# A tile's values padded from 198 to 256 places in a masked-matmul graph-attention kernel, a five-deep mask ring in place of six, and eight compares moved between VectorE and ScalarE

## The chip, the core and the metric

The kernel runs on one core of a Trainium2 chip. TensorE (PE) multiplies, its weight loads (PEld) overlap the multiplications; VectorE (DVE) and ScalarE (ACT) do elementwise work; GpSimd (POOL) does a few small things; SyncE (SP) issues the DMAs. The metric is the device time of one execution in microseconds. Before: 1782.24 us, the median of three runs (1779.88 to 1790.67).

## What is computed

A graph-attention layer over 8192 nodes with 4 heads of 32 values, added to its input and layer-normalised:

```python
A_tilde = A + jnp.eye(n, dtype=A.dtype)
mask = A_tilde > 0
Wh = (H @ W.T).reshape(n, HEADS, D_K)
score_l = jnp.einsum('nhd,hd->nh', Wh, a_l)
score_r = jnp.einsum('nhd,hd->nh', Wh, a_r)
e = score_l[:, :, None] + score_r.T[None, :, :]
e = jnp.where(e >= 0, e, NEG_SLOPE * e)
e = jnp.where(mask[:, None, :], e, -jnp.inf)
alpha = jax.nn.softmax(e, axis=2)
out = jnp.einsum('nhm,mhd->nhd', alpha, Wh).reshape(n, OUT_DIM)
x = _layernorm(x + jax.nn.elu(out))
```

The leaky ReLU makes exp(e) one of two products of a factor of the row and a factor of the column: one where score_l + score_r >= 0 (branch 0), the other elsewhere (branch 1). So the softmax sums are two 0/1-masked matrix products per head, over values that carry the column's factor.

## The kernel before

The 8192 rows are four chunks of 2048. There are 16 passes of 32 steps. Passes 0 to 3 are "narrow": half of chunk 0 (1024 rows) and two heads each. Passes 4 to 15 are "wide": a whole chunk and one head; passes 4, 8 and 12 are the first of a chunk. A step takes two tiles of 128 columns (i = 0, 1). For each step:

- `compare` makes the sign mask `bmask` (fp8) from the row scores `lrow`, on ScalarE (L505) or on VectorE (L706). `on_vector(q)` says how many of a step's compares VectorE makes; there are two in a wide step and four half-size ones in a narrow step. ScalarE compares AH = 3 steps ahead (it does step q + 3 in its loop of step q), VectorE two ahead.
- `mask_b` (VectorE, L725) ands the sign mask with the adjacency bits in `acache`: the mask of branch 0, in place. `mask_c` (VectorE, L730) makes branch 1's mask in `cmask`.
- TensorE (L414) does 32 matmuls with `bmask` as weights (the b half), and 32 with `cmask` (the c half), 99 bf16 values moving in each: three parts of 33 (a value is the sum of three bf16 numbers). `half_done` counts finished b halves, `mm_done` whole steps.

The values of a head are made in passes 0 and 1 in `vt` (three parts, by ScalarE at L477 and VectorE at L651 and L656), used from there, and stored to `v_scratch` in DRAM. From pass 2 on, each step loads two tiles of them into the ring `vring` (4 slots, `load_v`, L258 for a narrow and L260 for a wide step). A tile has VW = 198 values: branch 0's 99, then branch 1's 99. So in a slot the four operands of a wide step start at bytes 0 (i = 0, branch 0), 396 (i = 1, branch 0), 198 (i = 0, branch 1) and 594 (i = 1, branch 1).

The rings set who waits. `bmask` has BR = 6 buffers: a compare of step q waits until the b half of step q - BR is done. `cmask` has CR = 3.

```python
wait(act, half_done, q - BR + 1)
wait(act, c_ready, q - BR + 1)
```

The adjacency comes in blocks of 2 MB (`abuf`, two DMAs each). TensorE turns and packs one (`turn_block`, L383, 32 matmuls into the one PSUM bank `trp`) at the start of the step that the table `TURNED` gives; ScalarE empties it into `acache` (`evacuate`, L474) two steps later for blocks 16 to 63 (turned every 2 or 3 steps, from step 32 to 144) and three steps later for the rest (every 3 or 4 steps), each time behind that loop's compare. The next turn waits for that.

At a pass's first step VectorE reduces the sums of the last pass out of PSUM (L736, `take_first_sums` waits for the last b half), and over the next steps weighs and adds them; where a chunk is done, passes 4, 8 and 12 (and 2) also do its statistics at steps 8 and 9 (L826) and ScalarE its normalisation at steps 13 to 20 (L516).

Of the kernel before, what the change touches and what calls it, by code (L numbers as in the profile page):

```python
# [6 lines left out]
def gat_kernel(nc, x, adj, W, a_l, a_r, out):  # L7
    fp32, bf16, fp8, i16, i32 = mybir.dt.float32, mybir.dt.bfloat16, mybir.dt.float8e4, mybir.dt.int16, mybir.dt.int32
    ALU, ACT, AX = mybir.AluOpType, mybir.ActivationFunctionType, mybir.AxisListType
    P = 128  # L10
    N, D = x.shape
    H, DK = a_l.shape
    SLOPE, EPS = 0.2, 1e-5
    NT = N // P
    SUB = 8
# [3 lines left out]
    JC = 2 * SUB  # L19
# [2 lines left out]
    QUADS = NT // BITS  # L22
    E = DK + 1
    S3 = 3 * E
    VW = 2 * S3
    WH = H * DK + 2 * H
    XG = NT // 4
    G = 8
# [56 lines left out]
    def on_vector(q):  # L85

        w, s = WHERE[q]
        if s % 4 == 3:
            return 0
        if w == 0:  # L90
            return 2 if s == 0 else 0 if s < 2 else 2 if s % 2 == 0 and s % 8 != 6 else 1
        if w == 1:
            return 0 if s < 6 else (2 if s % 3 == 0 else 1)
        if narrow(w):
            return 0 if s < 5 else 1 if s % 5 == 0 else 2
        return 0 if s < 6 or s in (10, 17, 22, 29) or (w % 4 == 0 and s in (8, 9)) else 1

    ON_VECTOR = [0]
    for q in range(Q):
# [5 lines left out]
    HALVES = [slice(0, SUB), slice(SUB, JC)]  # L105
    ROWS_DONE = [sum(len(js) for _, js in FINISHED[:e]) for e in range(len(FINISHED) + 1)]

    BR, CR, VR, VS, XS, AH = 6, 3, 4, 3, 6, 3
    ITEMS = 4 * SUB
    PB = 512 // S3  # L110
    FIRST_BANKS = ITEMS // 2 // PB
# [7 lines left out]
    with ctx:  # L119
        def sb(name, shape, dt):  # L120
            return ctx.enter_context(nc.sbuf_tensor(name, shape, dt))

        def sem(name):
            return ctx.enter_context(nc.semaphore(name))
# [17 lines left out]
        acol = sb("acol", [P, 2], fp32)  # L142
        ablk = sb("ablk", [P, 2 * H], fp32)
        fac = sb("fac", [P, 2, BITS], fp32)
        vt = sb("vt", [P, VS, 2, G, 2, S3], bf16)
        acc = sb("acc", [P, ITEMS, E], fp32)
        dn = sb("dn", [P, ITEMS], fp32)
        den = sb("den", [P, ITEMS // 2], fp32)
# [13 lines left out]
        ov, em = (late[:, (2 + k) * JC * DK:(3 + k) * JC * DK].rearrange("p (i d) -> p i d", d=DK) for k in range(2))  # L162
        zz = late[:, 4 * JC * DK:4 * JC * DK + JC * D].rearrange("p (j d) -> p j d", d=D)

        VF = 2 * G * 2 * E
        vf = vring.rearrange("p k u n -> p (k u n)").bitcast(fp32)[:, 0:VF].rearrange("p (i e) -> p i e", e=E)
        vr = late[:, 4 * JC * DK + SUB * D:4 * JC * DK + SUB * D + VF].rearrange("p (i e) -> p i e", e=E)
        cached = acache.rearrange("p b h m n -> p (b h m n)").bitcast(fp32)
        WHOLE = 4 * QUADS * HALF // 4
        wh = cached[:, WHOLE - NT * H * E:].rearrange("p (t w) -> p t w", w=H * E)  # L170
# [13 lines left out]
        trp = ctx.enter_context(nc.psum_tensor("trp", [P, HALF // 2], fp32))  # L184

        consts_zero, consts, w_in, a_in = sem("consts_zero"), sem("consts"), sem("w_in"), sem("a_in")
        fac_set, ones_set = sem("fac_set"), sem("ones_set")
        w_tr, ablk_done, wa_done, wt_done = (sem(s) for s in ("w_tr", "ablk_done", "wa_done", "wt_done"))
        x_in = [sem(f"x_in{s}") for s in range(XS)]
        x_tr, x_copied, wh_done, wh_copied = sem("x_tr"), sem("x_copied"), sem("wh_done"), sem("wh_copied")  # L190
# [27 lines left out]
        def _(sp):  # L218
# [43 lines left out]
            def store_v(n):  # L262

                h, g = 2 * (n // NG), n % NG
                sp.wait_ge(v_lo, n + 1)
                sp.dma_start(v_dram[h:h + 2, :, G * g:G * g + G].rearrange("u q t w -> q u (t w)"),
                             vt[:, n % VS].rearrange("q u t b e -> q u (t b e)")).then_inc(v_out[n % VS], 16)

            def as_bytes(rows, c, half, s):

# [70 lines left out]
        def _(pe):  # L341
# [60 lines left out]
            def step(q):  # L402
                w, s = WHERE[q]

                opened = set()

                def product(mask, u, j, b, values):

                    bank, at = PLACE[(b * 2 + u) * SUB + j]
                    opening = s == 0 and bank not in opened  # L410
                    if opening:
                        opened.add(bank)
                        wait(pe, bank_free, BANKS * (w - 1) + bank + 1)
                    return nc.tensor.matmul(psum[:, bank, at * S3:(at + 1) * S3], mask[:, j * P:(j + 1) * P], values,  # L414
                                            start=opening, stop=True, skip_group_check=True)

                def values(u, i, b):
                    if w < JUST_MADE:
                        return vt[:, q // EVERY_STEPS % VS, u, 2 * (s % EVERY_STEPS) + i, b]
                    at = i * VW + b * S3  # L420
                    return vring[:, q % VR, u if narrow(w) else 0, at:at + S3]

                ORDER = [(i, u, j) for i in range(2) for u in range(2) for j in range(SUB)]
                if s == 0:
                    ORDER = [(i, u, j) for u in range(2) for j in range(SUB) for i in range(2)]
                for n in TURNED[q]:
                    turn_block(n)
                if w < JUST_MADE:
                    pe.wait_ge(v_lo, q // EVERY_STEPS + 1)
                else:  # L430
                    pe.wait_ge(v_in[q % VR], 16 * ((q - JUST_MADE * STEPS) // VR + 1))
                pe.wait_ge(b_ready, q + 1)
                for i, u, j in ORDER:
                    last = product(bmask[:, q % BR, u, i], u, j, 0, values(u, i, 0))
                last.then_inc(half_done, 1)
                pe.wait_ge(c_ready, q + 1)
                for i, u, j in ORDER:
                    last = product(cmask[:, q % CR, u, i], u, j, 1, values(u, i, 1))
                last.then_inc(mm_done, 1)
# [9 lines left out]
        def _(act):  # L449
# [24 lines left out]
                nc.scalar.copy(acache[:, c % 2, half, m].bitcast(i16), trp[:, :]).then_inc(evac_done, 1)  # L474

            def part(n, e, src, done):
                nc.scalar.copy(vt[:, n % VS].rearrange("p u t b e -> p (u t b) e")[:, :, e:e + E], src).then_inc(done, 1)  # L477

            def highest(n):
                act.wait_ge(v_prod, n + 1)  # L480
# [77 lines left out]
        def _(dve):  # L558
# [72 lines left out]
            def weigh(n):  # L631
                h, g = 2 * (n // NG), n % NG
                if n == 0:
                    dve.wait_ge(vv_done, 2)
                if n < NG:
                    dve.wait_ge(wh_copied, 4 * (g + 1))
                wait(dve, v_rest, n)
                wait(dve, v_hi, n)
                w4 = wh[:, G * g:G * g + G, h * E:(h + 2) * E].rearrange("p t (u e) -> p u t e", e=E)
                v5 = vf.rearrange("p (u t b) e -> p u t b e", u=2, b=2)  # L640
                for b in range(2):
                    vb = vv[:, G * g:G * g + G, h:h + 2, b].rearrange("p t (u o) -> p u t o", o=1).to_broadcast([P, 2, G, E])
                    last = nc.vector.tensor_tensor(v5[:, :, :, b], w4, vb, ALU.mult)  # L643
                last.then_inc(v_prod, 1)

            def rest(n):
                dst = vt[:, n % VS].rearrange("p u t b e -> p (u t b) e")
                dve.wait_ge(v_hi, n + 1)
                wait(dve, v_mid, n)
                wait(dve, v_lo, n)  # L650
                nc.vector.tensor_tensor(vr, vf, dst[:, :, 0:E], ALU.subtract).then_inc(v_rest, 1)  # L651

            def lowest(n):
                dst = vt[:, n % VS].rearrange("p u t b e -> p (u t b) e")
                dve.wait_ge(v_mid, n + 1)
                nc.vector.tensor_tensor(dst[:, :, 2 * E:S3], vr, dst[:, :, E:2 * E], ALU.subtract).then_inc(v_lo, 1)  # L656

            def make_uu_exponents():
                dve.wait_ge(lrw_done, 1)
# [274 lines left out]
        @block.gpsimd  # L934
        def _(pool):
            nc.gpsimd.memset(ablk[:, :], 0.0).then_inc(consts_zero, 1)
            nc.gpsimd.memset(identf[:, :], 0.0).then_inc(consts_zero, 1)
            pool.wait_ge(consts_zero, 2)
            nc.gpsimd.affine_select(out=identf[:, :], in_=identf[:, :], compare_op=ALU.not_equal, fill=1.0, base=0,
                                    pattern=[[-1, P]], channel_multiplier=1).then_inc(consts, 1)  # L940
            for k in range(BITS):
                nc.gpsimd.memset(fac[:, 0, k:k + 1], FACTOR[k]).then_inc(fac_set, 1)
                nc.gpsimd.memset(fac[:, 1, k:k + 1], 1.0 / FACTOR[k]).then_inc(fac_set, 1)
            for k in range(BITS):
                for i in range(2):
                    column = wh[:, 2 * k + i::G].rearrange("p g (h e) -> p g h e", e=E)[:, :, :, DK]
                    last = nc.gpsimd.memset(column, FACTOR[k])
                last.then_inc(ones_set, 1)
            pool.wait_ge(rmax1_done, 1)
            nc.gpsimd.partition_all_reduce(rmax[:, :], rmax1[:, :], P, bass.bass_isa.ReduceOp.max).then_inc(rmax_done, 1)  # L950

            for e, (done, js) in enumerate(FINISHED):
                mine = vrs[:, js[0]:js[-1] + 1]
                pool.wait_ge(mv_ready, e + 1)
                wait(pool, y_ready, ROWS_DONE[e - (e == len(FINISHED) - 1)])
                nc.gpsimd.tensor_tensor(mine, mv[:, js[0]:js[-1] + 1, 1], epsc[:, 0:len(js)], ALU.add).then_inc(var_done, 1)  # L956
                pool.wait_ge(var_done, e + 1)
                nc.gpsimd.tensor_tensor(mine, mine, epsc[:, JC:JC + len(js)], ALU.pow).then_inc(vrs_done, 1)
# [26 lines left out]
```

## Time and profile before

| | us |
|---|---|
| median of three runs | 1782.24 (1779.88 to 1790.67) |
| the profiled execution, its own time | 1779.54 |
| its span, from first to last instruction | 1777.8 |
| PE busy / PEld busy | 1647.8 / 1626.5 |
| DVE busy | 1685.2 |
| ACT busy | 1667.8 |
| POOL busy | 26.2 |
| all DMA queues | 368.10 MB, mean 207 GB/s |

A row of a timeline gives start, length, engine, line and what was done how often, and in brackets the idle time before it and what ended it. A matmul's row lasts until its last result is out, some 0.2 us behind its start, so the pace is read between starts. The passes start (first matmul) at 44.7, 176.7, 304.1, 421.6, 534.1, 643.9, 746.0, 847.5, 948.8, 1054.9, 1156.0, 1258.8, 1360.3, 1462.5, 1560.6 and 1658.6 us; the last matmul ends at 1756.8.

### The profile page before, as it was taken

How to read it: one execution, taken by the hardware profiler on the slowest of the kernel's cores; microseconds unless marked ns; L12 is line 12 of the kernel's file. 1: busy time of each engine (PE TensorE's matmuls, PEld its weight loads, DVE VectorE, ACT ScalarE, POOL GpSimd, SP SyncE). 2: the span in 40 equal slices, each digit the busy share in tenths (PEclk: the TensorE clock that was granted, in tenths of full speed). 3: DMA queues.
4: the chain of work that ended last, by engine and by line, in shares of the span. 5: the costliest groups of instructions: out<-in, count | busy, mean ns of one | idle time of the engine just before them, and what ended most of it. 6: DMA issues, size and time to landing. Idle time of an engine off the chain costs nothing. (4 is left out here: it accounts for less than half of the span.)

```text
span 1777.8 us, 80971 instructions
## 1 busy us (share of the span) xinstructions
PE 1647.8 (93%) x37067; PEld 1626.5 (91%) x37067; DVE 1685.2 (95%) x1905; ACT 1667.8 (94%) x1246; POOL 26.2 (1%) x36
## 2 busy tenths in 40 slices
PE   6788898999999999999999999999999999999995
PEld 6788798899999999999999999999999998999995
DVE  6999999998979989999999999999899999999997
ACT  4999999989899999999999999999999999999992
POOL 0000000000001000000000100000000100000000
PEclk9899999999999999999999999999999999999998
DMA  8996888999998876675766676676667131121111
GB/s 278 344 346 206 277 293 266 341 313 328 310 307 293 257 246 198 205 243 182 244 202 223 207 242 215 209 235 208 224 189 236 35 82 58 37 58 37 35 37 37
DMA packets 241476, 368.10 MB, mean 207 GB/s; under 512 B 12912, under 2 KB 103408, under 8 KB 239600
## 3 DMA queue, kind: packets, MB, share of 16 engines
q1 hardware_dynamic: 241136, 362.92, 62.9%
q8 instruction: 292, 4.78, 1.1%
q14 instruction: 48, 0.39, 0.1%
HBM read 345.57 MB, written 17.30 MB: 204 GB/s over the span
## 5 line engine op out<-in xcount | busy, mean ns | idle before, releaser
L505 ACT ACTIVATE bmask<-lrow,rtab 128x2048 fp8e4<-128x2048 f32 (+1 forms) x975 | 1547.9, 1666 | 49.8 <-PE psum L414 47.5
L414 PE MATMUL psum<-vring,cmask 128*128 128x99 bf16 x14336 | 716.4, 208 | 30.5 <-DVE cmask L730 26.5
L414 PE MATMUL psum<-vring,bmask 128*128 128x99 bf16 x14336 | 722.0, 208 | 19.2 <-issue 15.6
L414 PEld LDWEIGHTS psum<-vring,cmask 128*128 128x128 fp8e4 x14336 | 662.0, 98 | 42.5 <-DVE cmask L730 35.8
L414 PEld LDWEIGHTS psum<-vring,bmask 128*128 128x128 fp8e4 x14336 | 667.4, 97 | 21.3 <-issue 17.5
L730 DVE SCALAR_TENSOR_TENSOR cmask<-acache,bmask 128x1024 int32<-128x1024 int32 x512 | 623.5, 1218 | 19.8 <-PE psum L414 19.5
L725 DVE SCALAR_TENSOR_TENSOR bmask<-acache,bmask 128x1024 int32<-128x1024 int32 x512 | 624.1, 1219 | 8.4 <-ACT bmask L505 4.6
L706 DVE TENSOR_SCALAR bmask<-lrow,rtab 128x2048 fp8e4<-128x2048 f32 (+1 forms) x305 | 316.8, 1052 | 0.0
L383 PE MATMUL trp<-pack,abuf 128*128 128x64 bf16 x4096 | 143.9, 194 | 32.3 <-ACT acache L474 23.5
L383 PEld LDWEIGHTS trp<-pack,abuf 128*128 128x128 bf16 x4096 | 132.6, 99 | 35.2 <-issue 35.0
L414 PE MATMUL psum<-vt,bmask 128*128 128x99 bf16 x2048 | 107.1, 211 | 12.2 <-issue 9.7
L414 PE MATMUL psum<-vt,cmask 128*128 128x99 bf16 x2048 | 105.4, 210 | 7.1 <-issue 5.2
L414 PEld LDWEIGHTS psum<-vt,bmask 128*128 128x128 fp8e4 x2048 | 98.0, 99 | 13.7 <-issue 13.4
L414 PEld LDWEIGHTS psum<-vt,cmask 128*128 128x128 fp8e4 x2048 | 97.6, 99 | 8.1 <-issue 6.0
L736 DVE TENSOR_REDUCE acc<-psum 128x165 f32<-128x495 f32 (+1 forms) x112 | 61.4, 620 | 39.4 <-PE psum L414 39.4
L474 ACT CAST acache<-trp 128x512 int16<-128x512 f32 x128 | 73.8, 576 | 4.1 <-PE trp L383 3.7
L956 POOL TENSOR_TENSOR vrs<-mv,epsc 128x8 f32<-128x8 f32 (+1 forms) x6 | 4.9, 814 | 1710.9 <-DVE mv L833 1710.9
L511 ACT ACTIVATE late<-late 128x512 f32<-128x512 f32 (+1 forms) x17 | 10.3, 605 | 21.1 <-DVE late L799 21.1
L516 ACT ACTIVATE late<-late,nmr,vrs 128x128 f32<-128x128 f32 x56 | 24.2, 487 | 6.2 <-DVE nmr L839 6.2
L457 ACT COPY acache<-psum 128x256 f32<-128x256 f32 x32 | 10.2, 375 | 19.1 <-DVE acache L595 19.1
L651 DVE TENSOR_TENSOR late<-vring,vt 128x1056 f32<-128x1056 f32 x16 | 20.0, 1253 | 2.4 <-ACT vt L477 2.4
L643 DVE TENSOR_TENSOR vring<-acache,vv 128x528 f32<-128x528 f32 x32 | 21.1, 702 | 0.5 <-ACT vv L525 0.5
(64 smaller groups left out, 264.1 us busy)
## 6 DMA issues: line engine op xcount, KB each, us to landing
abuf<-in_adj_dram SPq DMA_DIRECT2D x256, 1024.0 KB, 8.4
vring<-v_scratch SPq DMA_DIRECT2D x384, 99.0 KB, 2.9
lrow<-l_scratch SPq DMA_DIRECT2D x16, 1024.0 KB, 7.9
v_scratch<-vt SPq DMA_DIRECT2D x16, 792.0 KB, 11.2
vring<-v_scratch SPq DMA_DIRECT2D x64, 198.0 KB, 6.0
cmask<-in_x_dram SPq DMA_DIRECT2D x16, 256.0 KB, 5.0
late<-in_x_dram SPq DMA_DIRECT2D x16, 256.0 KB, 5.2
out_dram<-late SPq DMA_DIRECT2D x16, 256.0 KB, 3.6
```

The source lines that it names most:

```text
L383: last = nc.tensor.matmul(trp[:, j * P // 2:(j + 1) * P // 2], block_hi, pack[:, k], start=(k == 0 and j == 0), stop=True, skip_group_chec ...
L414: return nc.tensor.matmul(psum[:, bank, at * S3:(at + 1) * S3], mask[:, j * P:(j + 1) * P], values, start=opening, stop=True, skip_group_c ...
L474: nc.scalar.copy(acache[:, c % 2, half, m].bitcast(i16), trp[:, :]).then_inc(evac_done, 1)
L505: last = nc.scalar.activation(to, rows, ACT.Relu, bias=rtab[:, 2 * s + i, H + h:H + h + 1], scale=BIG, saturate=False)
L511: nc.scalar.activation(em[:, rows], em[:, rows], ACT.Exp).then_inc(em_done, 1)
L516: nc.scalar.activation(zz[:, j], zz[:, j], ACT.Identity, bias=nmr[:, j:j + 1], scale=vrs[:, j:j + 1]).then_inc(y_ready, 1)
L643: last = nc.vector.tensor_tensor(v5[:, :, :, b], w4, vb, ALU.mult)
L651: nc.vector.tensor_tensor(vr, vf, dst[:, :, 0:E], ALU.subtract).then_inc(v_rest, 1)
L706: last = nc.vector.tensor_scalar(to, rows, rtab[:, 2 * s + i, h:h + 1], None, ALU.is_ge, saturate=False)
L725: nc.vector.scalar_tensor_tensor(m, adj_words(q), bit_of(q), m, ALU.bitwise_and, ALU.bitwise_and).then_inc(b_ready, 1)
L730: nc.vector.scalar_tensor_tensor(mask_words(cmask[:, q % CR]), adj_words(q), bit_of(q), mask_words(bmask[:, q % BR]), ALU.bitwise_and, ALU ...
L736: nc.vector.tensor_reduce(acc[:, START[b]:START[b] + n], psum[:, b, 0:n * S3].rearrange("p (i s e) -> p i e s", s=3, e=E), AX.X, ALU.add). ...
```

## The change

A tile now takes VW = 256 values: branch 0 at 0, branch 1 at SP = 100 (one pad between), and a pad of 57 behind; in a slot of `vring` the four operands start at bytes 0, 512, 200 and 712. `vt` is laid out likewise, the pads are set to zero once by GpSimd, and the first store waits for that. So a wide step's load is 128 KB, where it was 99, a narrow step's 256 KB (198), and a store 1024 KB (792). The number of transfers is the same. `BR` goes from 6 to 5. In `on_vector`, VectorE now makes one compare of steps 8 and 9 of passes 4, 8 and 12, and none of step 13 of passes 14 and 15.

```diff
-    VW = 2 * S3
+    SP = S3 + 1
+    VW = 256
...
-        return 0 if s < 6 or s in (10, 17, 22, 29) or (w % 4 == 0 and s in (8, 9)) else 1
+        return 0 if s < 6 or s in (10, 17, 22, 29) or (w > 4 * (NC - 1) + 1 and s == 13) else 1
...
-    BR, CR, VR, VS, XS, AH = 6, 3, 4, 3, 6, 3
+    BR, CR, VR, VS, XS, AH = 5, 3, 4, 3, 6, 3
...
-        vt = sb("vt", [P, VS, 2, G, 2, S3], bf16)
+        vt = sb("vt", [P, VS, 2, G, VW], bf16)
...
+        def parts_of(n, e):
+
+            return vt[:, n % VS, :, :, 0:2 * SP].rearrange("p u t (b s) -> p (u t) b s", b=2)[:, :, :, e:e + E]
...
+                if n == 0:
+                    sp.wait_ge(pads_set, 1)
...
-                        return vt[:, q // EVERY_STEPS % VS, u, 2 * (s % EVERY_STEPS) + i, b]
-                    at = i * VW + b * S3
+                        return vt[:, q // EVERY_STEPS % VS, u, 2 * (s % EVERY_STEPS) + i, b * SP:b * SP + S3]
+                    at = i * VW + b * SP
...
+            nc.gpsimd.memset(vt.rearrange("p k u t w -> p (k u t) w")[:, :, SP - 1:SP], 0.0)
+            nc.gpsimd.memset(vt.rearrange("p k u t w -> p (k u t) w")[:, :, SP + S3:VW], 0.0).then_inc(pads_set, 1)
```

VectorE's queue in pass 8, in the loops of steps 6 and 7 (L725 is `mask_b`, L730 `mask_c`, L812 and L819 belong to the last pass's sums), before:

```order
898 L725 SCALAR_TENSOR_TENSOR bmask<-acache,bmask 128x1024
899 L730 SCALAR_TENSOR_TENSOR cmask<-acache,bmask 128x1024
900 L725 SCALAR_TENSOR_TENSOR bmask<-acache,bmask 128x1024
901 L730 SCALAR_TENSOR_TENSOR cmask<-acache,bmask 128x1024
902 L819 SCALAR_TENSOR_TENSOR late<-late 128x16x32
903 L725 SCALAR_TENSOR_TENSOR bmask<-acache,bmask 128x1024
```

and of the change (its lines are five further down: `mask_b` is L730, `mask_c` L735, the compare L711):

```order
900 L730 SCALAR_TENSOR_TENSOR bmask<-acache,bmask 128x1024
901 L711 TENSOR_SCALAR bmask<-lrow,rtab 128x2x1024
902 L735 SCALAR_TENSOR_TENSOR cmask<-acache,bmask 128x1024
903 L730 SCALAR_TENSOR_TENSOR bmask<-acache,bmask 128x1024
904 L711 TENSOR_SCALAR bmask<-lrow,rtab 128x2x1024
905 L735 SCALAR_TENSOR_TENSOR cmask<-acache,bmask 128x1024
906 L824 SCALAR_TENSOR_TENSOR late<-late 128x16x32
```

Two compares (of steps 8 and 9) now stand ahead of the second masks of steps 6 and 7. Passes 4 and 12 have the same. Near step 13 of pass 15 VectorE's queue was

```order
1554 L725 SCALAR_TENSOR_TENSOR bmask<-acache,bmask 128x1024
1555 L706 TENSOR_SCALAR bmask<-lrow,rtab 128x2x1024
1556 L730 SCALAR_TENSOR_TENSOR cmask<-acache,bmask 128x1024
1557 L725 SCALAR_TENSOR_TENSOR bmask<-acache,bmask 128x1024
1558 L706 TENSOR_SCALAR bmask<-lrow,rtab 128x2x1024
```

and is now

```order
1556 L730 SCALAR_TENSOR_TENSOR bmask<-acache,bmask 128x1024
1557 L711 TENSOR_SCALAR bmask<-lrow,rtab 128x2x1024
1558 L735 SCALAR_TENSOR_TENSOR cmask<-acache,bmask 128x1024
1559 L730 SCALAR_TENSOR_TENSOR bmask<-acache,bmask 128x1024
1560 L735 SCALAR_TENSOR_TENSOR cmask<-acache,bmask 128x1024
```

where the second compare has gone; pass 14 has the same. No turn or evacuation is moved.

## Rows read from the trace of the kernel before

**Rows 1.** The page, part 1: busy us, share, instructions.

```profile
PE 1647.8 (93%) x37067; PEld 1626.5 (91%) x37067; DVE 1685.2 (95%) x1905; ACT 1667.8 (94%) x1246; POOL 26.2 (1%) x36
```

**Rows 2.** Windows of passes 1, 2, 6, 8, 14; columns in line one.

```profile
core 0: us, PE busy (x) PEld busy (x) DVE busy (x) ACT busy (x) POOL busy (x), PEclk, DMA share, GB/s
...
177.00:304.00 127.00, 108.70 (x2460) 106.79 (x2457) 123.08 (x141) 127.00 (x131) 0.00 (x0) 0.97 0.84 277
304.00:421.00 117.00, 107.18 (x2477) 106.00 (x2478) 106.41 (x135) 109.23 (x118) 3.15 (x2) 0.99 0.98 325
...
746.00:848.00 102.00, 100.69 (x2319) 99.80 (x2317) 98.58 (x96) 98.81 (x59) 0.00 (x0) 1.00 0.66 210
...
949.00:1055.00 106.00, 101.38 (x2340) 100.39 (x2337) 102.10 (x132) 105.76 (x78) 5.69 (x2) 1.00 0.70 222
...
1559.00:1657.00 98.00, 93.59 (x2052) 92.01 (x2049) 98.00 (x96) 94.02 (x51) 0.00 (x0) 1.00 0.18 47
```

**Rows 3.** Waits in passes 5 to 7: us in total, times, longest.

```profile
ACT bmask L505 <- PE psum L414: 11.8, 18, 1.8
DVE acc L736 <- PE psum L414: 10.3, 3, 3.9
...
PE psum L414 <- DVE cmask L730: 3.7, 7, 0.7
```

**Rows 4.** Waits in passes 13 to 15 (and the end of 12).

```profile
PE psum L414 <- DVE cmask L730: 13.4, 25, 1.4
```

**Rows 5.** PE's timeline: parts of one b half, i = 0, then 1.

```profile
797.74 0.78 PE L414 MATMUL psum<-vring,bmask 128*128 128x99 bf16 x14
...
798.40 0.90 PE L414 MATMUL psum<-vring,bmask 128*128 128x99 bf16 x16
```

**Rows 6.** PE's timeline: a wide step, a turn, the next step.

```profile
837.97 1.60 PE L414 MATMUL psum<-vring,bmask 128*128 128x99 bf16 x32
839.41 1.59 PE L414 MATMUL psum<-vring,cmask 128*128 128x99 bf16 x32
840.83 1.10 PE L383 MATMUL trp<-pack,abuf 128*128 128x64 bf16 x32
841.76 1.60 PE L414 MATMUL psum<-vring,bmask 128*128 128x99 bf16 x32
```

**Rows 7.** Timeline of ACT: ring waits in pass 6 and in pass 2.

```profile
821.27 13.68 ACT L505 ACTIVATE bmask<-lrow,rtab 128x2048 fp8e4<-128x2048 f32 x7 [0.39 <-PE psum L414]
...
340.82 6.35 ACT L505 ACTIVATE bmask<-lrow,rtab 128x1024 fp8e4<-128x1024 f32 x6 [0.67 <-PE psum L414]
```

**Rows 8.** The page, part 5: the evacuation.

```profile
L474 ACT CAST acache<-trp 128x512 int16<-128x512 f32 x128 | 73.8, 576 | 4.1 <-PE trp L383 3.7
```

**Rows 9.** Timeline: DVE at the start of pass 7.

```profile
846.27 3.84 DVE L736 TENSOR_REDUCE acc<-psum 128x165 f32<-128x495 f32 x7 [3.42 <-PE psum L414]
```

**Rows 10.** Timeline, pass 8: ACT's compares from step 4, DVE's mask of step 4.

```profile
949.38 13.37 ACT L505 ACTIVATE bmask<-lrow,rtab 128x2048 fp8e4<-128x2048 f32 x7
...
956.32 1.22 DVE L725 SCALAR_TENSOR_TENSOR bmask<-acache,bmask 128x1024 int32<-128x1024 int32 x1
```

**Rows 11.** DVE's timeline in pass 8: a compare and what follows.

```profile
961.80 1.28 DVE L706 TENSOR_SCALAR bmask<-lrow,rtab 128x2048 fp8e4<-128x2048 f32 x1
963.00 1.22 DVE L730 SCALAR_TENSOR_TENSOR cmask<-acache,bmask 128x1024 int32<-128x1024 int32 x1
```

**Rows 12.** PE's timeline in pass 8: two waits.

```profile
964.28 1.60 PE L414 MATMUL psum<-vring,cmask 128*128 128x99 bf16 x32 [1.25 <-DVE cmask L730]
...
979.51 1.09 PE L383 MATMUL trp<-pack,abuf 128*128 128x64 bf16 x32 [1.23 <-ACT acache L474]
```

**Rows 13.** Waits in pass 8, then in pass 12: us in total, times, longest.

```profile
DVE bmask L725 <- ACT bmask L505: 1.3, 1, 1.3
...
DVE bmask L725 <- ACT bmask L505: 1.0, 1, 1.0
```

**Rows 14.** DMA queues in pass 2: packets, MB, share of 16 engines.

```profile
q1 hardware_dynamic: 25742, 37.64, 96.3%
```

More of the change, by code:

```diff
@@ L163, in gat_kernel @@
         zz = late[:, 4 * JC * DK:4 * JC * DK + JC * D].rearrange("p (j d) -> p j d", d=D)
+        def parts_of(n, e):
+            return vt[:, n % VS, :, :, 0:2 * SP].rearrange("p u t (b s) -> p (u t) b s", b=2)[:, :, :, e:e + E]
         VF = 2 * G * 2 * E
-        vf = vring.rearrange("p k u n -> p (k u n)").bitcast(fp32)[:, 0:VF].rearrange("p (i e) -> p i e", e=E)
-        vr = late[:, 4 * JC * DK + SUB * D:4 * JC * DK + SUB * D + VF].rearrange("p (i e) -> p i e", e=E)
+        vf = vring.rearrange("p k u n -> p (k u n)").bitcast(fp32)[:, 0:VF].rearrange("p (t b e) -> p t b e", b=2, e=E)
+        vr = late[:, 4 * JC * DK + SUB * D:4 * JC * DK + SUB * D + VF].rearrange("p (t b e) -> p t b e", b=2, e=E)
         cached = acache.rearrange("p b h m n -> p (b h m n)").bitcast(fp32)
@@ L186, in gat_kernel @@
         consts_zero, consts, w_in, a_in = sem("consts_zero"), sem("consts"), sem("w_in"), sem("a_in")
-        fac_set, ones_set = sem("fac_set"), sem("ones_set")
+        fac_set, ones_set, pads_set = sem("fac_set"), sem("ones_set"), sem("pads_set")
         w_tr, ablk_done, wa_done, wt_done = (sem(s) for s in ("w_tr", "ablk_done", "wa_done", "wt_done"))
@@ L265, in store_v @@
                 sp.wait_ge(v_lo, n + 1)
+                if n == 0:
+                    sp.wait_ge(pads_set, 1)
                 sp.dma_start(v_dram[h:h + 2, :, G * g:G * g + G].rearrange("u q t w -> q u (t w)"),
-                             vt[:, n % VS].rearrange("q u t b e -> q u (t b e)")).then_inc(v_out[n % VS], 16)
+                             vt[:, n % VS].rearrange("q u t w -> q u (t w)")).then_inc(v_out[n % VS], 16)
             def as_bytes(rows, c, half, s):
@@ L476, in part @@
             def part(n, e, src, done):
-                nc.scalar.copy(vt[:, n % VS].rearrange("p u t b e -> p (u t b) e")[:, :, e:e + E], src).then_inc(done, 1)
+                nc.scalar.copy(parts_of(n, e), src).then_inc(done, 1)
             def highest(n):
@@ L639, in weigh @@
                 w4 = wh[:, G * g:G * g + G, h * E:(h + 2) * E].rearrange("p t (u e) -> p u t e", e=E)
-                v5 = vf.rearrange("p (u t b) e -> p u t b e", u=2, b=2)
+                v5 = vf.rearrange("p (u t) b e -> p u t b e", u=2)
                 for b in range(2):
@@ L646, in rest @@
             def rest(n):
-                dst = vt[:, n % VS].rearrange("p u t b e -> p (u t b) e")
                 dve.wait_ge(v_hi, n + 1)
@@ L650, in rest @@
                 wait(dve, v_lo, n)
-                nc.vector.tensor_tensor(vr, vf, dst[:, :, 0:E], ALU.subtract).then_inc(v_rest, 1)
+                nc.vector.tensor_tensor(vr, vf, parts_of(n, 0), ALU.subtract).then_inc(v_rest, 1)
             def lowest(n):
-                dst = vt[:, n % VS].rearrange("p u t b e -> p (u t b) e")
                 dve.wait_ge(v_mid, n + 1)
-                nc.vector.tensor_tensor(dst[:, :, 2 * E:S3], vr, dst[:, :, E:2 * E], ALU.subtract).then_inc(v_lo, 1)
+                nc.vector.tensor_tensor(parts_of(n, 2 * E), vr, parts_of(n, E), ALU.subtract).then_inc(v_lo, 1)
             def make_uu_exponents():
```

## The prediction

> **What bounds the kernel now.** The page's busy shares come first and say little: PE 93%, DVE 95%, ACT 94% [rows 1]. Which of the three sets the pace changes from pass to pass, so I cut the span at the passes' starts and read the windows, then the waits of each window, then the timeline at the places where somebody waits.
>
> In pass 1 ACT is busy 127.00 of 127 us [rows 2]: ACT sets the pace and PE waits for evacuations. In passes 2 to 4 PE does (107.18 of 117 in pass 2, with short stalls inside its halves that the profile puts down to nothing), beside DMA engines that are busy 0.98 of pass 2 [rows 2]. In passes 5 to 7 PE is busy 100.69 of 102 [rows 2]; it waits for second masks 3.7 us in three passes, and ACT waits for PE 11.8 us and DVE 10.3 [rows 3]. A pass has two halves here. At its start DVE must wait for PE's last sums (3.42 us [rows 9]), is then behind with reductions and weights, and PE takes each second mask as it comes; by about step 12 DVE has caught up and the other 20 steps run at PE's own pace. From the statistics of pass 12 on there are few turns left, and DVE is busy 98.00 of 98 [rows 2] while PE waits for it [rows 4]. So a faster PE pays in passes 2 to 4 and in two thirds of a pass in 5 to 11; DVE work counts in full from pass 12 on.
>
> **Padding, PE side.** Two rows show one b half. For i = 0 (bytes 0) the pace is (0.78 - 0.207)/13 = 44.1 ns, for i = 1 (byte 396) (0.90 - 0.207)/15 = 46.2 [rows 5], with 0.207 for a matmul's own length. Same weights, same 99 columns: only the place of the values differs. 198 bytes from 396 touch 14 pieces of 16 bytes; from 0, 198 or 594 they touch 13. I take that as the cause, as a guess that fits. After the change all four starts (0, 512, 200, 712) touch 13. A wide step without a turn now takes 2.86 us (837.97 to 840.83 [rows 6]); 64 x 44.1 is 2.82. I take 0.036 us a step. The Trainium skill (TensorE: Matmul & The Clock Gate, Back-to-back issue gap) has N/2.4 + 2.5 ns, 43.75 for 99 columns: the 44.1 agrees, the 46.2 does not, and by that rule alone, which goes by columns, the padding gains nothing. How many steps get it: 96 in passes 2 to 4, 20 of 32 in passes 5 to 7 and 9 to 11 (120), some 28 in pass 0 and 8 in pass 8: 252 x 0.036 = **-9.1 us**. The bounds are 0 and all 512 steps, -18.4.
>
> **Padding, DMA side.** A narrow step's load grows by 58 KB, so a narrow pass of 32 moves 1.9 MB more. In pass 2 the queue moved 37.64 MB in 96.3% of 117 us [rows 14]: 3.0 us a MB, 5.7 us more, where about 4 are free. So pass 2 could end 2 to 4 us later, or have more late loads; pass 3 had more room. The wide passes use 0.66 to 0.70 of the engines [rows 2] and the stores fall in passes 0 and 1 (0.84 in pass 1 [rows 2]); there it is hidden. I take **+2.5**, bounds 0 and +11 (both passes in full). The Trainium skill (DMA: Bandwidth & Descriptors, How a descriptor splits into AXI transactions) makes an unaligned piece pay for the 256-byte block it starts in. By that, 792 bytes at mixed starts cost some 29 bus beats of 32 bytes and 1024 aligned bytes 32, so 10% more and not 29%; an estimate from that page, about +1 in place of +2.5. The pads' zeroing by GpSimd and the first store's wait lie in the setup, where GpSimd has little else. The 48 casts and subtractions into `vt` move as many values: 0.
>
> **Ring of five.** ACT's compare of step q waited for the b half of q - 6, now of q - 5: one step, 2.86 us [rows 6], later wherever ACT stands at the ring, as in [rows 7]. Queued behind the waiting compare are the evacuations, and PE's next turn waits for them; behind the mask is DVE.
> (a) DVE. In pass 8 ACT ends step 4's two compares near 953.3 (949.38 and two of 1.91) and DVE takes them at 956.32 [rows 10]: 3.0 us of cover against 2.86. At the pass's first steps the cover is under 1 us, but there DVE goes on to wait for PE's sums anyway (3.42 [rows 9]). So nothing is lost in wide passes, by little. In pass 3 I allow +1.
> (b) Turns. In narrow passes with four compares on ACT: 4 x 1.06 (6.35 for six [rows 7]) = 4.2, the evacuation 0.58 [rows 8], signals some 0.2: 5.0 us from the b half of the turn's own step. The next turn, two steps on, can start 1.43 + 2.86 = 4.3 us from it. So each such turn stalls PE some 0.7 us, where before it had 2.2 to spare. Of these there are 4 in pass 2 and 2 in pass 3, and 4 in pass 4 with two wide compares at 1.95 (13.68 for seven [rows 7]), 0.4 each: 5.8 together. About half should count, as PE's own stalls hide some: +3.
> (c) Passes 0 and 1. ACT never waits there and is the bound in pass 1; with five it must wait for PE a few times in pass 0, up to one step in all: +2.5.
> Sum **+6.5**, bounds +1 and +16.
>
> **The compares.** A compare costs DVE 1.20 us (961.80 to 963.00 [rows 11]). In pass 8 two of them, 2.4 us, come while DVE has no idle and PE takes masks as they come; back come DVE's 1.3 us of waiting for ACT [rows 13], since ACT has 3.9 us less to do: +1.1, less the turn that waited 1.23 us for ACT [rows 12], which lies in the same stretch and so is no gain of its own. Pass 12: 2.4 - 1.0 [rows 13] = +1.4, and as DVE is busy from there to the end it stays. Pass 4 has PE as bound: 0. Passes 14 and 15: -1.20 each, in full, as DVE is at 98.00 of 98 [rows 2]: -2.4. Together **+0.1**; bounds -2.4 and +4.8.
>
> **Sum.** -9.1 + 2.5 + 6.5 + 0.1 = 0. The profiled execution's own time was 1779.5, the median of the runs 2.7 above. I predict the median: **1782 us**, no change. Less than 1% either way (1764.4 to 1800.1) is about what a measurement of this kernel can't tell from no change.
>
> **Rivals.**
> *The ring costs nothing.* For it: ACT has idle time in the PE-bound passes [rows 3], and a block's evacuation may go out earlier than I reckon. Against: in pass 2 ACT does stand at the ring [rows 7]. Then -9 to -18 + 0 to 2.5 + 0: 1766 to 1776, say 1771.
> *ACT's lead runs out (slower).* The cover of 3.0 us in [rows 10] is one ring step plus 0.15. If ACT loses a little more than a step's time, DVE waits at step 4 of every wide pass, just where PE takes masks as they come, and the evacuations of (b) count in full. Each of 11 starts would lose about 1.3 (14.3), the turns of (b) 5.8 and passes 0 to 3 some 5: 25 - 9 + 2.5 = +18.5, 1801. It decides once ACT arrives over 3.0 us later than now. Against it: ACT makes up time at steps 6, 8 and 9, and the faster PE frees buffers sooner.
> *Transfers bound passes 2 and 3.* Two times 5.7, plus late loads: with the rest of the sum 1791. For it: 96.3% [rows 14]. Against: no turn of pass 2 waited for its block. The Trainium skill (DMA: Bandwidth & Descriptors, Latency and other measured facts) warns of row pitches in HBM at large powers of two, and a partition's values now lie 32 KiB apart. The adjacency's rows are 32 KiB apart too, and pass 2 moves 325 GB/s [rows 2] with them.
> *The place of the values is not what sets the pace* (46.2 has another cause, as being the second tile): no -9, so 1791.
>
> **How the numbers follow.** Forecast (about even, 1777 to 1788) 0.50; ring free 0.20; lead runs out 0.12; transfers 0.10; no pace gain 0.08. Faster by over 1% needs the far end of the second case: 0.10. Slower by over 1%: most of the third and a little of the fourth, 0.12. Within 1%: 0.78. The range 1767 to 1800 leaves out half of each end.
>
> **What would show it.** i = 1 of a b half at 44 ns, not 46; a wide PE-bound step of 2.82. Passes 6 and 10 shorter by 0.7 us. ACT's waits for PE longer in passes 2 to 7. PE's waits for evacuations up in passes 2 to 4. DVE without a wait for ACT in passes 8 and 12, passes 14 and 15 each 1.2 shorter than 98.0. DMA share near 1 in pass 2. It is wrong if DVE waits for ACT at steps 3 to 6 of wide passes, or if i = 1 still runs at 46.

## The result: 1801.0 us, slower by 1.1%

| | before | after |
|---|---|---|
| median of seven runs, us | 1785.2 (1779.9 to 1790.7) | 1801.0 (1798.0 to 1812.8) |
| ratio, 95% interval | | 1.011 (1.0091 to 1.0129) |
| span of the profiled execution | 1777.8 | 1799.2 |

The ratio is not the quotient of the two medians (1.0089, 15.8 us); by the ratio the loss is some 20 us, and the ratios are what the runs below are compared by. The forecast was 1782 with a range of 1767 to 1800, so the time lies just outside, and over 1% slower had been given 0.12.

The page of the kernel after, part 1, answers to [rows 1], and its windows of passes 1, 2, 6, 7, 8, 12 and 14 to [rows 2]:

```profile
PE 1644.9 (91%) x37067; PEld 1619.6 (90%) x37067; DVE 1692.5 (94%) x1909; ACT 1662.3 (92%) x1242; POOL 28.7 (2%) x38
```

```profile
core 0: us, PE busy (x) PEld busy (x) DVE busy (x) ACT busy (x) POOL busy (x), PEclk, DMA share, GB/s
181.00:311.00 130.00, 109.75 (x2441) 108.03 (x2439) 122.95 (x140) 125.89 (x130) 0.00 (x0) 0.95 0.83 279
311.00:435.00 124.00, 110.52 (x2497) 108.73 (x2498) 105.33 (x132) 110.12 (x119) 3.15 (x2) 0.96 0.96 326
764.00:864.00 100.00, 98.30 (x2293) 97.44 (x2291) 97.54 (x95) 94.78 (x57) 0.00 (x0) 1.00 0.67 219
864.00:969.00 105.00, 100.76 (x2312) 99.96 (x2309) 98.71 (x96) 98.26 (x59) 0.00 (x0) 0.98 0.67 223
969.00:1079.00 110.00, 102.14 (x2333) 100.57 (x2329) 106.47 (x138) 106.62 (x77) 5.69 (x2) 0.98 0.70 224
1381.00:1486.00 105.00, 96.76 (x2136) 95.04 (x2134) 102.69 (x132) 101.44 (x71) 5.69 (x2) 0.97 0.32 101
1584.00:1681.00 97.00, 92.97 (x2053) 91.01 (x2050) 96.95 (x95) 95.64 (x52) 0.00 (x0) 1.00 0.19 57
```

PE is busy 2.9 us less than before, ACT 5.5 less, DVE 7.3 more (4.8 of it by six compares gained and two lost, 1.2 each). All three have a smaller share of a longer span, so time went into waiting. PE's 2.9 us hides something, though: the padding alone takes some 14 us off PE's busy time (e2 below), so the rest of the change put some 11 back. By pass the spans grew in passes 0 to 3 (2.8, 4.0, 6.5 and 1.6 us), in 7, 8 and 12 (3.5, 4.4 and 3.4) and in 5 (1.5); passes 6, 9, 10, 14 and 15 shrank (0.9, 2.4, 1.0, 1.1 and 1.2).

The padding did to PE's pace what was forecast. Parts of one b half of the kernel after, i = 0 and then i = 1, on PE's timeline, with a step without a wait and the start of a turn below:

```profile
811.96 0.78 PE L421 MATMUL psum<-vring,bmask 128*128 128x99 bf16 x14
...
812.66 0.83 PE L421 MATMUL psum<-vring,bmask 128*128 128x99 bf16 x15
...
817.57 1.58 PE L421 MATMUL psum<-vring,bmask 128*128 128x99 bf16 x32
818.98 1.58 PE L421 MATMUL psum<-vring,cmask 128*128 128x99 bf16 x32
820.39 1.10 PE L390 MATMUL trp<-pack,abuf 128*128 128x64 bf16 x32
```

That is (0.78 - 0.208)/13 = 44.0 ns and (0.83 - 0.208)/14 = 44.4, where i = 1 had 46.2 [rows 5]; a step takes 2.82 us, where it took 2.86 [rows 6].

The waits of the whole run, before and then after (us in total, times, longest):

```profile
ACT bmask L505 <- PE psum L414: 47.5, 66, 2.1
...
PE trp L383 <- ACT acache L474: 23.5, 15, 7.1
...
DVE bmask L725 <- ACT bmask L505: 4.6, 5, 1.6
```

```profile
ACT bmask L512 <- PE psum L421: 75.5, 92, 2.6
...
PE trp L390 <- ACT acache L481: 50.1, 31, 6.9
DVE bmask L730 <- ACT bmask L512: 48.5, 41, 2.5
```

Three waits grew together: ACT for a free mask buffer (+28.0), PE's turn of a block for ACT's evacuation of the one before (+26.6), and DVE for ACT's compares (+43.9). They stand in a row: with five buffers ACT waits for PE, is late, and both others wait for ACT. Which of the last two costs the time the profile doesn't say.

The turns' waits are no longer a matter of the first passes. In passes 5 to 12, before and then after:

```profile
PE trp L383 <- ACT acache L474: 1.8, 3, 1.2
```

```profile
PE trp L390 <- ACT acache L481: 14.5, 11, 4.4
```

The waits of passes 1 to 4 grew by as much, from 12.4 to 26.3 us. The longest of passes 5 to 12 is at the start of pass 12. ACT's timeline and PE's there, before:

```profile
1347.99 15.26 ACT L505 ACTIVATE bmask<-lrow,rtab 128x2048 fp8e4<-128x2048 f32 x8
1363.15 0.57 ACT L474 CAST acache<-trp 128x512 int16<-128x512 f32 x1
...
1360.33 1.58 PE L414 MATMUL psum<-vring,bmask 128*128 128x99 bf16 x32
1361.75 1.78 PE L414 MATMUL psum<-vring,cmask 128*128 128x99 bf16 x32
1363.86 1.09 PE L383 MATMUL trp<-pack,abuf 128*128 128x64 bf16 x32 [0.33 <-ACT acache L474]
```

and after:

```profile
1372.43 15.25 ACT L512 ACTIVATE bmask<-lrow,rtab 128x2048 fp8e4<-128x2048 f32 x8
1387.59 0.57 ACT L481 CAST acache<-trp 128x512 int16<-128x512 f32 x1
...
1380.66 1.58 PE L421 MATMUL psum<-vring,bmask 128*128 128x99 bf16 x32
1382.07 1.80 PE L421 MATMUL psum<-vring,cmask 128*128 128x99 bf16 x32
1388.30 0.91 PE L390 MATMUL trp<-pack,abuf 128*128 128x64 bf16 x14 [4.43 <-ACT acache L481]
```

Here ACT makes two wide compares for every step, without a pause, 15.25 us for four steps, while PE needs 2.8 us a step. The evacuation stands behind these eight compares. Before, it began 2.8 us after PE's first matmul of the pass (1363.15 and 1360.33), now 6.9 us (1387.59 and 1380.66): ACT came 4.1 us later against PE, which is more than the one step that the ring took away. Before, there was no room to spare here either: PE waited 0.33.

Such a wait has a second price. PE's timeline in pass 7, and the windows before and around it:

```profile
871.44 1.09 PE L390 MATMUL trp<-pack,abuf 128*128 128x64 bf16 x32 [0.99 <-ACT acache L481]
...
883.28 1.47 PE L390 MATMUL trp<-pack,abuf 128*128 128x64 bf16 x32 [2.27 <-ACT acache L481]
884.56 2.85 PE L421 MATMUL psum<-vring,bmask 128*128 128x99 bf16 x32
```

```profile
866.00:881.00 15.00, 13.57 (x306) 13.06 (x304) 15.00 (x19) 15.00 (x10) 0.00 (x0) 1.00 0.64 215
881.00:888.00 7.00, 4.73 (x81) 4.72 (x81) 7.00 (x8) 5.11 (x5) 0.00 (x0) 0.76 0.65 213
```

After the wait of 2.27 us a b half takes 2.85 us, where it takes 1.58, and the granted clock of the window is 0.76: half of it at 1.2 GHz. Before, the windows of passes 4 to 14 had 1.00; now passes 7, 8 and 12 have 0.98, 0.98 and 0.97, pass 2 0.96 (0.99 before [rows 2]), and the whole span 0.979 where it had 0.987. How much this costs is seen best where only the ring was changed (e1 below).

### The profile page after: what moved, and what is told of

Read it like the earlier page. It is cut to its first block and busy times, and to the rows that moved or that the text cites. A ratio compares the mean times of both kernels' runs of the same rounds, so it can differ in the third digit from the quotient of the medians.

```text
span 1799.2 us, 80980 instructions
## 1 busy us (share of the span) xinstructions
PE 1644.9 (91%) x37067; PEld 1619.6 (90%) x37067; DVE 1692.5 (94%) x1909; ACT 1662.3 (92%) x1242; POOL 28.7 (2%) x38
## 5 line engine op out<-in xcount | busy, mean ns | idle before, releaser
L421 PE MATMUL psum<-vring,bmask 128*128 128x99 bf16 x14336 | 716.9, 209 | 21.9 <-issue 14.9
L730 DVE SCALAR_TENSOR_TENSOR bmask<-acache,bmask 128x1024 int32<-128x1024 int32 x512 | 624.1, 1219 | 52.4 <-ACT bmask L512 48.5
L735 DVE SCALAR_TENSOR_TENSOR cmask<-acache,bmask 128x1024 int32<-128x1024 int32 x512 | 623.1, 1217 | 3.0 <-PE psum L421 2.6
L711 DVE TENSOR_SCALAR bmask<-lrow,rtab 128x2048 fp8e4<-128x2048 f32 (+1 forms) x309 | 321.7, 1055 | 1.4 <-PE psum L421 1.4
L741 DVE TENSOR_REDUCE acc<-psum 128x165 f32<-128x495 f32 (+1 forms) x112 | 61.4, 621 | 23.7 <-PE psum L421 23.7
```

Of the source, the lines that this page charges most:

```text
L711: last = nc.vector.tensor_scalar(to, rows, rtab[:, 2 * s + i, h:h + 1], None, ALU.is_ge, saturate=False)
L730: nc.vector.scalar_tensor_tensor(m, adj_words(q), bit_of(q), m, ALU.bitwise_and, ALU.bitwise_and).then_inc(b_ready, 1)
L735: nc.vector.scalar_tensor_tensor(mask_words(cmask[:, q % CR]), adj_words(q), bit_of(q), mask_words(bmask[:, q % BR]), ALU.bitwise_and, ALU ...
L741: nc.vector.tensor_reduce(acc[:, START[b]:START[b] + n], psum[:, b, 0:n * S3].rearrange("p (i s e) -> p i e s", s=3, e=E), AX.X, ALU.add). ...
```

## The experiments

All times are set against the kernel before, run beside them on the same chip; its median there lay between 1782.3 and 1783.8 us. The ratio comes with its 95% interval. "Evacuation first" means that ScalarE's evacuation goes ahead of the compare in its loop.

| run | edit | median us | ratio (95%) |
|---|---|---|---|
| the change | | 1801.0 | 1.0110 (1.0091 to 1.0129) |
| e1 | ring of five alone | 1810.6 | 1.0151 (1.0120 to 1.0182) |
| e2 | padding to 200, ring of six | 1777.5 | 0.9970 (0.9954 to 0.9986) |
| e3 | compare table alone | 1783.5 | 1.0014 (0.9995 to 1.0032) |
| e4 | the change with the old table | 1807.5 | 1.0140 (1.0108 to 1.0171) |
| e5 | the change with 200 for 256 | 1799.6 | 1.0077 (1.0054 to 1.0101) |
| e6 | the change, evacuation first | 1785.7 | 1.0012 (0.9996 to 1.0029) |
| e7 | padding to 200, ring of seven | 1775.3 | 0.9935 (0.9914 to 0.9955) |
| e8 | other places | 1790.6 (a single run) | |
| e9 | ring of five alone, evacuation first | 1787.0 | 1.0035 (1.0017 to 1.0052) |
| e10 | e2, evacuation first | 1775.6 | 0.9959 (0.9945 to 0.9972) |
| e11 | e7, compare table's last part | 1773.6 | 0.9957 (0.9937 to 0.9977) |
| e12 | e11, evacuation first | 1768.1 | 0.9920 (0.9894 to 0.9947) |

**e1, the ring alone**, on the kernel before:

```diff
-    BR, CR, VR, VS, XS, AH = 6, 3, 4, 3, 6, 3
+    BR, CR, VR, VS, XS, AH = 5, 3, 4, 3, 6, 3
```

> The kernel before with BR = 5 alone. Ring theory (the loss is the ring of five, less what the pace gives): 1785 + 16 + 9 = about 1810, 1803 to 1816, PE's waits for evacuations at L383 near 50 us in place of 23.5 and DVE's waits for ACT's compares near 45 us. Transfer theory (the larger loads and stores cost the time): 1785 to 1790.

1810.6 us, 1.5% slower, by the ratio 27 us: the ring is more than the whole loss. Its waits (same columns as above):

```profile
ACT bmask L505 <- PE psum L414: 82.6, 94, 2.6
...
DVE bmask L725 <- ACT bmask L505: 60.7, 50, 2.4
PE trp L383 <- ACT acache L474: 58.2, 34, 7.2
```

The waits are not all of it. Part 1 of its page:

```profile
PE 1662.3 (92%) x37067; PEld 1640.9 (91%) x37067; DVE 1688.0 (93%) x1905; ACT 1670.3 (92%) x1246; POOL 26.2 (1%) x36
```

With the same matmuls PE is busy 14.5 us longer than before (1647.8 [rows 1]), at a granted clock of 0.977 over the span where it was 0.987. By the clock's record in the two traces PE was busy 51.8 us at 1.2 GHz, where it had been 20.5, and some 17 us less at 2.4: the 14.5 us are work done at the lower clock, as after the wait in pass 7 above, and come on top of the waits.

**e2, the padding without the ring.** A tile of 200 values (branch 1 at 100, two pads) starts its operands at bytes 0, 400, 200 and 600, each with 13 pieces of 16 bytes, and leaves room for six mask buffers. On the changed kernel:

```diff
-    VW = 256
+    VW = 200
...
-    BR, CR, VR, VS, XS, AH = 5, 3, 4, 3, 6, 3
+    BR, CR, VR, VS, XS, AH = 6, 3, 4, 3, 6, 3
```

and `on_vector` as before.

> The padding with VW = 200 in place of 256 (operands at bytes 0, 400, 200, 600), BR = 6 and the compare table of before: the pace alone, with 1% more bytes. Pace theory (16-byte pieces): every half at 44.1 ns a matmul, time 1785 - 9 = 1776, 1770 to 1780. If the pace is worth nothing where other engines follow closely: 1785.

1777.5 us, ratio 0.9970: 5.3 us gained, where 9 were forecast. Part 1 of its page:

```profile
PE 1633.6 (92%) x37067; PEld 1607.4 (91%) x37067; DVE 1683.8 (95%) x1905; ACT 1667.0 (94%) x1246; POOL 26.6 (2%) x38
```

PE's busy time falls by 14.2 us, and 5.3 of them reach the run's time. Passes 5, 6 and 7 are shorter by 1.2, 0.9 and 0.8 us, as reckoned (0.7); passes 13 to 15, bound by DVE, by nothing. What is missing lies in passes 2 and 3 (longer by 1.7 and 1.6), whose length differs by more than that between profiled executions of like kernels (for pass 2: 117.2 us in e11, 116.7 in e7, 119.2 here).

**e3 and e4, the compare table** alone, and taken out of the change:

```diff
-        return 0 if s < 6 or s in (10, 17, 22, 29) or (w % 4 == 0 and s in (8, 9)) else 1
+        return 0 if s < 6 or s in (10, 17, 22, 29) or (w > 4 * (NC - 1) + 1 and s == 13) else 1
```

> The kernel before with the new compare table alone. From its rows: passes 8 and 12 longer by 1.1 and 1.4, passes 14 and 15 each shorter by 1.2: 1785, 1783 to 1787. If the table is what costs: 1790 or more.

> The changed kernel with the compare table of before. If the table was made to relieve ACT under a ring of five: slower than the changed kernel in passes 8 and 12 by 1 to 3 us each, 1803 to 1808. By the reckoning of the prediction: 1801, within 2.

Alone it costs nothing that can be measured (1.0014, the interval holds 1). Its parts are seen in the profiled passes: 8 and 12 longer by 2.9 and 2.4, 14 and 15 each shorter by 1.2. In the change it may help (1.0140 without, 1.0110 with; the intervals overlap, so this is not settled). Pass 12 of e4 is 0.7 us longer than the change's and pass 4 is 4.0 longer, while pass 8, for which 1 to 3 us had been expected, is as long in both (110.3 and 110.4). The likely reading is that two compares less are worth something to a late ACT, while with an ACT on time they only burden DVE; no run shows it by itself.

**e5, the bytes.** The changed kernel with VW = 200 and nothing else:

> The changed kernel with VW = 200 in place of 256: ring of five, new table, the same pace of 44.1 ns, but loads of 100 KB and 200 KB where it has 128 and 256. If the larger transfers cost nothing: 1801, within 2. If they cost what the prediction's sum has (+2.5): 1798. If pass 2 is bound by the transfers (its DMA share is near 1): 1790 to 1795, with pass 2 shorter by 4 us or more.

1.0077 in place of 1.0110. By the ratios the difference is 5.9 us, and the two intervals together leave it between nothing and some 11; by the medians there is none, as both lie 15.8 us above the kernel before. So the forecast's 2.5 is neither shown nor refuted. Pass 2 was not bound by them: it is as long with 200 (124.8 us) as with 256 (124.0), and its queue after the change,

```profile
q1 hardware_dynamic: 26147, 40.11, 94.9%
```

was no fuller than [rows 14].

**e6 and e9, the evacuation first.** In ScalarE's loop, in the changed kernel (e6) and in e1 (e9):

```diff
+                for n in EMPTIED[q]:
+                    evacuate(n)
                 if q + AH < Q:
                     compare(q + AH)
-                for n in EMPTIED[q]:
-                    evacuate(n)
```

> The changed kernel with ScalarE's evacuation ahead of the compare in its loop, so that it no longer stands behind the compare that waits for the ring. If the cost is the evacuation queued behind the waiting compare: PE's waits for evacuations fall from 50 us to under 20 and the time to about 1780. If the cost is ACT's lead itself, so that VectorE's masks come late: the waits for evacuations fall too, but VectorE still waits 40 us or more for compares and the time stays over 1792.

> The kernel before with BR = 5 and the evacuation ahead of the compare in ScalarE's loop; no padding, old table. If the queue behind the waiting compare is the ring's whole price: back to 1783 to 1786. If it is most of it, and VectorE's waits for compares (61 us with BR = 5) the rest: 1788 to 1795. If neither: 1810.

The changed kernel comes to 1785.7 us: 1.0012 in place of 1.0110, some 17 us of the 20 given back by the order of two calls (14 of 16 by the medians). The expectation had about 1780 if the queue were all of the cost and over 1792 if ACT's lead were, so some 6 us stay open here too. The ring of five alone comes to 1.0035 from 1.0151, 21 of 27 us. The waits of e9:

```profile
ACT bmask L505 <- PE psum L414: 52.3, 73, 2.1
DVE bmask L725 <- ACT bmask L505: 42.7, 40, 2.1
...
PE trp L383 <- ACT acache L474: 9.8, 8, 4.8
```

PE's waits for evacuations fall from 58.2 to 9.8 us, PE's busy time from 1662.3 to 1651.5 and the granted clock is back at 0.986, while DVE still waits 42.7 us for compares, and the time is nearly that of before. So most of DVE's waits are free, and the evacuation in the queue behind compares is what costs, with the lower clock that follows it. DVE waits for ACT where it would soon have waited for PE: in the changed kernel its waits for PE's last sums fell from 39.4 us (L736) to 23.7 (L741).

By passes, the profiled executions differ from that of the kernel before as follows (us, first matmul to first matmul). Like kernels differ by up to 4 us in pass 0 and 2 to 3 in passes 2 and 3, and e1's profiled execution is 4 us above its median, so the first two columns are rough:

| passes | 0, 1 | 2 to 4 | 5 to 7 | 8 | 9 to 11 | 12 | 13 to 15 |
|---|---|---|---|---|---|---|---|
| the change | +6.8 | +8.7 | +4.2 | +4.4 | -3.8 | +3.4 | -2.2 |
| e1, ring of five | +7.2 | +14.9 | +3.4 | +4.5 | -1.1 | +4.9 | 0.0 |
| e9, evacuation first | +2.2 | -2.0 | -0.7 | +4.6 | -0.8 | +2.5 | 0.0 |

Most of what the order gives back lies in passes 2 to 4. In pass 8 it gives nothing back. There, and in pass 12, PE waits more for second masks. Pass 8 before, and then in e9:

```profile
PE psum L414 <- DVE cmask L730: 2.0, 3, 1.3
```

```profile
PE psum L414 <- DVE cmask L730: 5.0, 4, 1.9
```

In these two passes DVE has new waits of up to 1.2 us for the compares of steps 8 and 9, both of which the table of before gives to ACT. So ACT's shorter lead does cost something there that is not the evacuation; no run takes that part by itself.

What is left over the whole run, 0.35% or 6 us, is the most that ACT's shorter lead costs in itself, together with what the new order costs or gives. With six buffers e10 stands at 0.9959 beside 0.9970 for e2, with seven e12 at 0.9920 beside 0.9957 for e11, both pairs with overlapping intervals, so 2 to 7 of the 21 us may be the order's own and not the ring's. e9 was expected lower (1783 to 1786) on the one theory and higher (1788 to 1795) on the mixed one; 1787.0 lies between.

**e8, other places.** SP = 102 and VW = 206, ring of six. It was built with the new compare table, which its expectation names wrongly as the table of before; only the pace is read from it.

> The padding with SP = 102 and VW = 206, ring of six, table of before: the operands of a wide step start at bytes 0 (i = 0, b half), 412 (i = 1, b half), 204 (i = 0, c half) and 616 (i = 1, c half). 16-byte theory: 198 bytes touch 13, 14, 14 and 13 pieces, so i = 1 of the b half and i = 0 of the c half run at 46 ns, the other two at 44. If the second tile's first branch is slow as such: only i = 1 of the b half. If any start off 8 bytes is slow: none (all four are multiples of 4, 204, 412 are not of 8), then 204 and 412 alike but by another rule, which this run does not tell apart.

PE's timeline, parts of the b half (i = 0, i = 1) and of the c half (i = 0, i = 1):

```profile
815.12 0.82 PE L421 MATMUL psum<-vring,bmask 128*128 128x99 bf16 x15
...
815.83 0.85 PE L421 MATMUL psum<-vring,bmask 128*128 128x99 bf16 x15
...
816.56 0.80 PE L421 MATMUL psum<-vring,cmask 128*128 128x99 bf16 x14
...
817.25 0.87 PE L421 MATMUL psum<-vring,cmask 128*128 128x99 bf16 x16
```

(0.82 - 0.207)/14 = 43.8, (0.85 - 0.207)/14 = 45.9, (0.80 - 0.207)/13 = 45.6 and (0.87 - 0.207)/15 = 44.2 ns. The slow ones are those at bytes 412 and 204, as the count of 16-byte pieces says (14, 14). Byte 204 belongs to the first tile's second branch, so the rival (the second tile is slow as such) falls. The places all fit: slow 396, 412 and 204; fast 0, 512, 200, 712 and 616, and 198 and 594 (44.5 ns).

But 396, 412 and 204 all lie 12 bytes past a multiple of 16, so by these alone it could be that offset and not the count. A narrow step of the kernel before tells the two apart. Its second head's values lie 792 bytes further in the slot, so eight matmuls of the c half (i = 0) start at byte 198 (13 pieces) and the next eight at byte 990, 14 bytes past a multiple of 16 (14 pieces). The eight at 198 and then the eight at 990, in pass 3 of the kernel before:

```profile
425.85 0.52 PE L414 MATMUL psum<-vring,cmask 128*128 128x99 bf16 x8
```

```profile
426.20 0.53 PE L414 MATMUL psum<-vring,cmask 128*128 128x99 bf16 x8
```

From start to start the first eight take 357 ns and the second eight 368, 44.6 and 46.0 ns each. In the same step's b half (i = 1) the eight at byte 396 take 367 ns, and the eight at 1188, 4 bytes past a multiple of 16 and 13 pieces, 351. So it is the count of pieces.

**e7 and e10 to e12, towards a better version.** All pad to 200. e7 has a ring of seven (with 200 values a tile seven buffers fit into SBUF; no run here tries 256 with six) and the old table; e10 is e2 with the evacuation first; e11 adds to e7 only the last part of the new table (no compare on VectorE at step 13 of passes 14 and 15); e12 is e11 with the evacuation first.

> The padding to 200 with a ring of seven and the table of before. Ring theory, with the same slope on the other side (28 us from six to five): far less is left, since PE's waits for evacuations are 22 us, most of them in the first two passes where the ring does not act: 1777.5 - 3 to - 8, 1769 to 1774. If the ring of six was already enough: 1777.

> The padding to 200 with a ring of six, the table of before and the evacuation ahead of the compare. PE's waits for evacuations (22 us with the compare first) lie mostly in passes 0 and 1, where ScalarE is the bound and its order moves no work away: if they only change their name, 1777; if the order frees PE there, 1765 to 1772, with pass 1 shorter by 2 us or more.

> The padding to 200, a ring of seven, the table of before with only its last part changed: step 13 of passes 14 and 15 without a compare on VectorE. By the changed kernel's rows passes 14 and 15 each lose 1.1 to 1.2 us: 1775 - 2.3 = 1773, 1769 to 1775.

> As the run before, with the evacuation ahead of the compare. With seven buffers few turns wait for an evacuation behind pass 1, so if the queue behind the compare was all that the order changes: the same, 1773, within 2. If the order helps PE in pass 1 too: 1766 to 1770.

The seventh buffer is worth at most a quarter of what the sixth was: e7 has 0.9935 (1775.3 us, just above what was expected) where e2 with six has 0.9970, but e11, with seven too, has 0.9957. e10 misses its low forecast: 0.9959 beside 0.9970 for e2 is no difference. Beside e2 it is also the control for e9: with six buffers PE seldom waits for an evacuation behind pass 1, and the order changes next to nothing. e11 is not measurably faster than e7 either (0.9957 and 0.9935, overlapping), though its passes 14 and 15 are each 1.2 us shorter in the profile: its first pass happened to take 135.7 us, e7's 131.6. All together, e12, is the fastest of the study: 1768.1 us, 0.9920 (0.9894 to 0.9947). It lies 14 us below the kernel before and 33 below the change. Its 1768.1 is what was expected if the order helps PE in pass 1 too (1766 to 1770): its pass 1 takes 124.9 us and e11's 126.8, pass 2 115.0 and 117.2. With four runs and overlapping intervals (0.9920 and 0.9957) that is likely, not shown.

## Why the prediction was wrong

*The pace of the values (-9.1).* Right in its cause, forecast from two rows: 44 ns at all places, and e8 moved the slow places to where the count of pieces puts them. By the rule from the Trainium skill (TensorE: Matmul & The Clock Gate, Back-to-back issue gap), N/2.4 + 2.5 ns, which the page gives for a matmul in isolation, all of them would be at 43.75; the traces show 46 for some places, so here the measurement decides. Its size was too large: e2 gives -5.3 (-2.5 to -8.2), and what is missing lies in passes 2 to 4 (together 0.8 us longer in e2's profiled execution), where 96 steps had been counted in full.

*The transfers (+2.5).* Not settled by e5 (nothing to some 11). That pass 2 would be bound by them is refuted.

*The compares (+0.1).* +2.5 alone (-0.9 to +5.7), with the tail's 2.4 us as reckoned and passes 8 and 12 each 1 to 2 worse than reckoned.

*"Ring of five" (+6.5, bounds +1 and +16).* This is the step that failed. Alone it costs 27 us (e1), outside its bounds, and the terms that fail are (b) and (c), with a part of (a).

Part (b) had the mechanism that costs, the evacuation queued behind compares that wait for the ring, and PE's next turn behind it. It priced that for ten turns of passes 2 to 4 at 0.4 to 0.7 us each and then halved it, +3. In e1 PE's waits for evacuations in these passes rose from 3.9 to 16.7 us, the longest 3.6, and the passes are 14.9 us longer. It took ACT to be standing at the ring when a turn comes. But where ACT makes all compares of a step it needs longer for a step than PE (15.25 us for four wide steps, PE 2.8 a step), so it runs without a pause and comes late by more than a step: 4.1 us at the start of pass 12. Part (b) was also never asked of passes 5 to 12, where ACT works so at each pass's start; the row of pass 12 before the change shows PE already waiting 0.33 us for it. Its cover there was nothing, and not a step: 14.5 us of such waits in the change, where 1.8 were. Part (c), +2.5 for passes 0 and 1, measured 7.2 in e1.

Part (a) said "So nothing is lost in wide passes, by little", and looked only at the cover of DVE's masks. DVE's waits for compares did rise (from 4.6 to 48.5 us), and e9 shows that most of them cost nothing; pass 8, 4.5 us longer with five buffers in either order, is where it does not hold.

The clock was in no term. After a wait PE runs some halves at 1.2 GHz, and in e1 that adds 14.5 us to PE's busy time.

*The rivals.* "ACT's lead runs out" had the right time (1801) with a chance of 0.12, but partly by luck. Over half of its price, 14.3 us for DVE at step 4 of wide passes, did not come (no such wait in the changed kernel); the rest, the evacuations counting in full, did, and it had 5.8 us for them in passes 2 to 4 and nothing for the later ones. The rival by which the place of the values doesn't matter is refuted.

*The signs named beforehand.* Seen: 44 ns, steps of 2.82, passes 6 and 10 shorter (0.9 and 1.0), PE's waits for evacuations up, ACT's for PE up, passes 14 and 15 shorter by 1.1 and 1.2, a DMA share of 0.96 in pass 2. Not seen: a DVE without waits for ACT in passes 8 and 12 (1.3 and 1.6 us). Of the two signs that were to show the forecast wrong, neither came: i = 1 runs at 44, and in wide passes of the changed kernel DVE waits for ACT at steps 0 and 1 and from step 7 on, not at steps 3 to 6. What showed it wrong, PE's waits for evacuations in wide passes, was not among the signs.

## What to carry to other kernels

Before taking a buffer out of a ring, list everything that is queued behind the instruction that waits for the ring, and for each item the time between its end and the moment its consumer needs it, in every stage; the item with the least cover sets the price here, and it needn't be the ring's own product. A transfer between engines that stands in a queue behind work for later steps is better put ahead of that work: here the order of two calls was worth 17 us of 20. To a wait of PE add what it then loses at the lower clock: with the ring of five alone that was 14.5 us of busy time. Ask also of a pad which size gives the effect: two pads a tile (e2) give the same pace as 58, for 1% more bytes, and leave room for a seventh buffer.

## What the runs showed of the hardware

The same 128x128 matmul with 99 bf16 values moving runs at 44 ns or at 46, by where the 198 bytes start: 46 where they touch 14 pieces of 16 bytes (starts at 396, 412, 204 and 990), 44 to 44.6 where they touch 13. A turn that waited 2.27 us was followed by a b half of 2.85 us in place of 1.58, at a granted clock of 0.76 over 7 us; in the 15 us before, PE had been busy 13.57.
